# Eight slots of 32 tokens in place of two tiles of 128 in a six-layer local attention

**Profiler page.** One profiled execution on the slowest core, in us unless ns is written; L12 is line 12 of the kernel. 1 busy time (PEld: TensorE's weight loads), 2 busy tenths in 40 slices (PEclk: granted clock), 3 DMA queues, 4 the chain that ended last, 5 costly groups with the idle time before them and its releaser, 6 DMA issues.

```text
span 361.7 us, 6680 instructions; the slowest of 8 cores (352.2 to 361.7 us)
## 1 busy us (share of the span) xinstructions
PE 282.8 (78%) x2475; PEld 186.3 (51%) x2496; DVE 287.0 (79%) x439; ACT 213.8 (59%) x421; POOL 151.1 (42%) x72
## 2 busy tenths in 40 slices
PE   7757876678978599967689956989685899668874
PEld 3534431347833368633378623678333677335763
DVE  1796149998689997599987699976899975999743
ACT  2516426467684576676475855576845767665633
POOL 2794008970055830075810276600558302767000
PEclk9955768799996889987699978699968999686996
DMA  6900000824004734006722018440048230080400
GB/s 177 299 23 0 2 1 17 190 86 103 2 2 93 199 121 103 2 0 150 261 50 56 2 23 199 189 103 4 0 108 265 68 76 2 0 219 16 104 2 7
DMA packets 21151, 30.05 MB, mean 83 GB/s; under 512 B 3200, under 2 KB 11904, under 8 KB 21120
## 3 DMA queue, kind: packets, MB, share of 16 engines
q1 hardware_dynamic: 21120, 29.63, 30.5%
HBM read 17.76 MB, written 0.07 MB: 49 GB/s over the span
## 4 chain that ended last, share of the span: by engine, by line
PE 45%; DVE 34%; issue 11%; ACT 6%; DMA 2%; POOL 0%; SPq 0%; DVEq 0%; ACTq 0%
DVE by_sin L1075 13%; PE ps L607 13%; PE ps L677 6%; PE ps L617 5%; DVE norm L1059 5%; DVE raw L1083 4%; PE ps L635 4%; PE ps L668 3%; PE ps L657 3%; PE ps L703 2%; DVE xmax L972 2%; PE ps L645 2%; DMA mask_u<-mask 2%; PE ps L566 2%; ACT kT L842 2%
## 5 line engine op out<-in xcount | busy, mean ns | idle before, releaser
L463 POOL TENSOR_TENSOR by_cos<-raw,rot_cos 128x1024 f32<-128x1024 f32 x24 | 66.4, 2768 | 147.6 <-ACT raw L816 147.6
L607 PE MATMUL ps<-w_qkv,xs 128*128 128x512 f32 x144 | 96.9, 784 | 7.1 <-DVE xs L1157 4.7
L472 POOL TENSOR_TENSOR by_sin<-by_sin,by_cos 128x1024 f32<-128x1024 f32 x24 | 62.8, 2616 | 25.4 <-DVE by_sin L1075 25.4
L1075 DVE TENSOR_TENSOR by_sin<-raw,rot_sin 128x512 f32<-128x512 f32 x48 | 65.1, 1395 | 4.8 <-ACT raw L816 4.8
L617 PE MATMUL ps<-in_a,raw 128*128 128x128 f32 x192 | 36.0, 319 | 21.3 <-DVE raw L1083 21.3
L617 PEld LDWEIGHTS ps<-in_a,raw 128*128 128x128 f32 x192 | 25.6, 163 | 44.4 <-DVE raw L1083 28.2
L607 PEld LDWEIGHTS ps<-w_qkv,xs 128*128 128x128 f32 x144 | 29.2, 244 | 29.6 <-issue 16.4
L816 ACT COPY raw<-ps 128x512 f32<-128x512 f32 x48 | 27.3, 582 | 24.7 <-PE ps L607 24.6
L1083 DVE TENSOR_TENSOR raw<-by_sin,inv_norm 128x1024 f32<-128x1024 f32 x24 | 37.2, 1549 | 0.2
L635 PE MATMUL ps<-kT,qT 128*32 128x128 f32 (+1 forms) x672 | 25.9, 272 | 12.3 <-ACT kT L842 11.9
L836 ACT COPY qT<-ps 128x512 f32<-128x512 f32 x24 | 14.1, 587 | 30.1 <-PE ps L617 30.1
(11 more groups left out here) (130 smaller groups left out, 455.2 us busy)
## 6 DMA issues: line engine op xcount, KB each, us to landing
v_win<-v_tok SPq DMA_DIRECT2D x84, 128.0 KB, 2.4
w_qkv<-Wqkv SPq DMA_DIRECT2D x18, 512.0 KB, 7.3
w_o<-Wo SPq DMA_DIRECT2D x6, 512.0 KB, 6.3
w<-W SPq DMA_DIRECT2D x6, 341.0 KB, 6.6
w<-W SPq DMA_DIRECT2D x6, 192.0 KB, 7.0
v_win<-v_tok SPq DMA_DIRECT2D x12, 64.0 KB, 2.1
squares<-pack_c SPq DMA_DIRECT2D x1, 704.0 KB, 8.8
probs<-pack_w SPq DMA_DIRECT2D x1, 640.0 KB, 6.6
```

The costliest lines, as they stand in the source:

```text
L463: nc.gpsimd.tensor_tensor(by_cos[:, t, g].rearrange("p (k h d) -> p k h d", k=2, d=HDIM), raw[:, t, g].rearrange("p (k h d) -> p k h d", k ...
L472: nc.gpsimd.tensor_tensor(by_sin[:, t, g], by_sin[:, t, g], by_cos[:, t, g], ALU.add)\
L607: nc.tensor.matmul(ps[:, FILL[i % 2], :], xs[:, tile_cols(t)], w, start=True, stop=True).then_inc(fill_mm, 1)
L1075: nc.vector.tensor_tensor(in_halves(by_sin[:, t, g])[:, :, :, half], in_halves(raw[:, t, g])[:, :, :, 1 - half], table[:, :, :, half].to_b ...
```

**Old kernel.**

| what | value |
|---|---|
| median time of 3 runs | 363.83 us (363.7 to 363.98) |
| the profiled execution's own span | 361.7 us (slowest of 8 cores, 352.2 to 361.7) |
| PE busy | 282.8 us, 78% (2475 matmuls) |
| DVE busy | 287.0 us, 79% |
| ACT busy | 213.8 us, 59% |
| POOL busy | 151.1 us, 42% |
| chain of waits by engine | PE 45%, DVE 34%, issue 11%, ACT 6%, DMA 2% |

**Task.**

```python
for i in range(6):
    x = attn_layer(shift_tokens(x), Wqkv[i], q_scale[i], k_scale[i], Wo[i]) + x
    x = ffn_layer(shift_tokens(x), ln_g[i], ln_b[i], W1[i], b1[i], W2[i], b2[i]) + x
# attn_layer: q, k, v = x @ Wqkv; q, k = l2norm * scale, rotary with a scale by position;
#   sim = q k^T * 8 over the window's own 32 keys and the 32 before; softmax; @ v; @ Wo
# ffn_layer: layernorm; a, gate = xn @ W1 + b1; (a * gelu(gate)) @ W2 + b2
```

**Patch.** The six layers are worked in slots of 32 tokens, in groups of two to five slots. A slot's q and k of a quarter of the heads stand in 32 of the 128 partitions, so four matmuls with 32 weight columns fill a bank. The fills leave out slots that no later layer looks at, and each core's stored tokens begin at slot 2: 8, 8, 7, 6, 6, 6 slots are filled in the six layers. Two groups per layer follow each other with their own banks. Sines, clamp, inverse norms and inverse sums read or write PSUM; the norms' reduction, too. Scores read q and k of 64 partitions without padding; the probabilities are turned in blocks of 32 by DVE; the values stay where they are filled; the weighing gives the turned result at once. The layer norm takes its mean and variance by matmuls with constant matrices. The rotary tables are built layer by layer on POOL, the first behind the cross attention's maxima. Zero matmuls stand at the start and in the last layer; the weight loads are issued in another order. The order of operations comes from a new table of times. Core of the diff:

```diff
...
+FIRST, MIDDLE, LAST = 0, 1, 2
+FILLED = {(layer, g): [list(range(min(layer - 1, 2), 5)), [5, 6, 7]][g - 1] for layer in range(1, DEPTH) for g in (MIDDLE, LAST)}
+FILLED |= {(0, FIRST): [0, 1], (0, MIDDLE): [2, 3, 4], (0, LAST): [5, 6, 7]}
+ASKED = FILLED | {(1, MIDDLE): [1, 2, 3, 4], (2, MIDDLE): [2, 3, 4]}
+MOST = max(len(slots) for slots in FILLED.values())
...
-AFTER_X1 = ["turn_x1", "statistics", "deviation", "normalise", "turn_normed", "feed", "gate_or_up", "load_gelu", "gelus",
-            "load_exp", "inner", "down", "new_x"]
+ORDER = {name: sorted(((STARTS[at] + WHEN[name][KIND[at]][part], at, part) for at in SEQUENCE for part in range(parts(name, at))))
+         for name in WHEN}
+PLACE = {name: {(at, part): n for n, (_, at, part) in enumerate(ORDER[name])} for name in WHEN}
...
             def load_out(layer):
-                wait(sp, y_mm, layer - 1, 1)
+                if layer:
+                    wait_layer(sp, y_mm, layer - 1)
                 sp.dma_start(w_o[:], Wo[layer].rearrange("(c p) d -> p c d", p=P)).then_inc(out_loaded, 16)
 
             def load_ffn(layer):
-                wait(sp, up_mm, layer - 1, 1)
+                if layer >= 2:
+                    wait_layer(sp, x_ready, layer - 2)
+                sp.dma_start(lcol[:, layer % 2], columns[layer]).then_inc(lcol_loaded[layer % 2], 16)
+                if layer:
+                    wait_layer(sp, gate_mm, layer - 1)
+                    wait_layer(sp, up_mm, layer - 1)
                 sp.dma_start(w_1[:], W1[layer]).then_inc(w1_loaded, 16)
-                wait(sp, down_mm, layer - 1, 1)
+                if layer:
+                    wait_layer(sp, down_mm, layer - 1)
                 sp.dma_start(w_2[:], W2[layer].rearrange("(c p) d -> p c d", p=P)).then_inc(w2_loaded, 16)
...
-            for layer in range(DEPTH):
-                move_values(layer, 0)
-                if layer:
-                    load_out(layer)
-                    load_ffn(layer)
+            load_qkv(1)
+            for layer in range(1, DEPTH):
+                load_out(layer)
+                load_ffn(layer)
                 if layer + 1 < DEPTH:
                     load_qkv(layer + 1)
-                move_values(layer, 1)
...
+            def table(layer, which):
+
+                first = FILLED[layer, MIDDLE][0] if layer else 0
+                lo, by = ((C_COS, C_SCALE), (C_SIN, C_SWAPPED))[which]
+                scale = in_c[:, by + QK * layer:by + QK * layer + QK].rearrange("p (o d) -> p o d", o=1)
+                nc.gpsimd.tensor_tensor((rot_cos, rot_sin)[which][:, layer % 2, first:],
+                                        in_c[:, lo + QK * first:lo + QK * SLOTS].rearrange("p (s d) -> p s d", d=QK),
+                                        scale.to_broadcast([P, SLOTS - first, QK]), ALU.mult).then_inc(pool_rot, 1)
...
+            def tables(at, part):
+
+                if at[0]:
+                    wait(pool, cos_done if part == 0 else sin_done, (at[0] - 1, LAST))
+                table(at[0] + 1, part)
+
+            def cosines(at, part):
+
+                layer, slot = at[0], FILLED[at][part]
+                wait(pool, raw_copied, at, part)
+                pool.wait_ge(pool_rot, 2 * layer + 1)
+                table = rot_cos[:, layer % 2, slot, :].rearrange("p (k o d) -> p k o d", k=2, o=1)
+                nc.gpsimd.tensor_tensor(by_cos[:, slot].rearrange("p (k h d) -> p k h d", k=2, d=HDIM),
+                                        raw[:, slot].rearrange("p (k h d) -> p k h d", k=2, d=HDIM),
+                                        table.to_broadcast([P, 2, PER_Q, HDIM]), ALU.mult).then_inc(cos_done.sem, 1)
...
+            def stay_warm(n):
+                for _ in range(n):
+                    nc.tensor.matmul(ps[:, FILL[0], :], still[:, 0:P], still[:], start=True, stop=True)
...
+            def fill(at, part):
+
+                layer, g = at
+                what, slots = fill_items(at)[part]
+                if layer == 0:
+                    pe.wait_ge(x0_ready, 2 if slots[-1] < SLOTS // TILES else 2 * TILES)
+                else:
+                    for other in range(3):
...
                 if n >= 2:
-                    wait_taken(pe, n - 2)
-                if what == "v":
-                    w = w_qkv[:, slot, 2 * INNER:].rearrange("p (h o d) -> p o h d", o=2, d=HDIM)[:, g]
-                else:
-                    w = w_qkv[:, slot, INNER * part + HALFW * g:INNER * part + HALFW * g + HALFW]
-                nc.tensor.matmul(ps[:, FILL[i % 2], :], xs[:, tile_cols(t)], w, start=True, stop=True).then_inc(fill_mm, 1)
...
+                    _, other, i = ORDER["fill"][n - 2]
+                    if fill_items(other)[i][0] == "qk":
+                        wait(pe, sin_done, other, i)
+                    else:
+                        wait(pe, v_copied, other, i - len(FILLED[other]))
+                for column_block in (2,) if what == "v" else (0, 1):
+                    pe.wait_ge(w_loaded[column_block][layer % 2], 16 * (layer // 2 + 1))
+                weights = w_qkv[:, layer % 2].rearrange("p (k q c) -> p k q c", k=3, q=QUARTERS)
+                width = 2 * ROW if what == "qk" else ROW
+                for i, slot in enumerate(slots):
+                    for q in range(QUARTERS):
+                        mm = nc.tensor.matmul(ps[WIN * q:WIN * q + WIN, FILL[n % 2], width * i:width * i + width],
+                                              xs[:, WIN * slot:WIN * slot + WIN],
+                                              weights[:, 0:2, q] if what == "qk" else weights[:, 2, q],
+                                              start=True, stop=True, skip_group_check=True, tile_position=(0, WIN * q))
+                mm.then_inc(fill_mm.sem, 1)
...
+                    nc.tensor.matmul(ps[:, banks[odd], 0:2 * width], ident_bf[:], hidden_keys.to_broadcast([P, 2, width]),
+                                     start=True, stop=False, skip_group_check=True)
+                for w, slot in enumerate(slots):
+                    for pair in range(2):
+                        lo = width * pair + 2 * WIN * w
+                        for q in range(QUARTERS):
+                            for odd in range(2):
+                                rows, cols = slice(HDIM * odd, HDIM * odd + HDIM), slice(WIN * q, WIN * q + WIN)
+                                mm = nc.tensor.matmul(ps[cols, banks[odd], lo:lo + 2 * WIN], qkT[rows, slot + 1, pair, cols],
+                                                      qkT[rows, slot:slot + 2, 2 + pair, cols], start=False, stop=True,
+                                                      skip_group_check=True, tile_position=(HDIM * odd, WIN * q))
+                mm.then_inc(s_mm.sem, 1)
...
+                for pair in range(2):
+                    for slot in range(first - 1, last + 1):
+                        lo, hi = max(slot, first) - first, min(slot + 1, last) - first
+                        keys = WIN * (2 * (slot - first) + 1) if slot >= first else 0
+                        n_cols = WIN * (hi - lo + 1)
+                        col = WIN * n * pair + WIN * lo
+                        for q in range(QUARTERS):
+                            rows = slice(WIN * q, WIN * q + WIN)
+                            for odd in range(2):
+                                d = HDIM * (2 * pair + odd)
+                                mm = nc.tensor.matmul(ps[HDIM * odd:HDIM * odd + HDIM, banks[q], col:col + n_cols],
+                                                      v_row[rows, slot + 1, d:d + HDIM],
+                                                      turned[rows, odd, pair, keys:keys + n_cols],
+                                                      start=(pair == 0 and slot < first), stop=True, skip_group_check=True,
+                                                      tile_position=(WIN * q, HDIM * odd))
+                mm.then_inc(pv_mm.sem, 1)
+
+            def last_layer_zeros(name, at):
+
+                if at[0] == DEPTH - 1:
+                    if name == "out_project":
+                        wait(pe, v_copied, SEQUENCE[-1])
...
+                nc.tensor.matmul(ps[:, ATT[SET[at]][0], T_X1:T_X1 + n], less_mean[:], xs1[:, lo:lo + n], start=True, stop=True)\
+                    .then_inc(x1c_mm.sem, 1)
+
+            def variance(at, _):
+                n = tokens(at)[1]
+                last_layer_zeros("variance", at)
+                wait(pe, squared_x1, at)
+                nc.tensor.matmul(ps[:, ATT[SET[at]][0], T_VAR:T_VAR + n], mean[:], centred2[:, SET[at], 0:n], start=True, stop=True)\
+                    .then_inc(var_mm.sem, 1)
...
             for t in range(TILES):
                 turn_cross_values(t)
             turn_cross(0)
             cross_out(0)
             turn_cross(1)
             cross_out(1)
...
+            run({"fill": fill, "turn_qk": turn_qk, "scores": scores, "values": values, "out_project": out_project,
```

(167 more changed lines are left out.)

852 lines of the change are left out of this document (411 added, 441 removed), and 3 rows, old and new, of the table WHEN.

**After the run.** Run time went down by 11.8%.

The changed kernel takes 321.64 us (median of 4 runs, 319.37 to 324.22) against 363.9 us: ratio 0.8821, 95% interval 0.8785 to 0.8856. It is 42 us faster, and 25 us slower than forecast, outside the range of 281 to 316. Some executions of every kernel here fall into a state that is some per cent slower; the medians are of all runs, the ratios of the undisturbed ones.

What follows compares the result with a forecast made beforehand. Latency and DVE were taken to share the bound. Cross attention 48 us, three early layers 120, three late layers 108, the last group's trailing 17 and output 4 summed to 297 us, range 281 to 316.

Steps and rivals of the forecast that it cites:

- the sines' passes over 512 elements: DVE's sines, read from PSUM: 691 ns instead of 1395 each, 41 passes replacing 48, about 65 us to 30.
- Overlap of small matmuls: Scores and values in a late layer: 448 records take some 15 us of PE; without overlap 49; chance of slower 0.04.
- the first fill: Start of the layers, after cross attention, which was put at 48 us.
- 36 us for a late layer: One group's path through a late layer: 32.5 us of stages plus 3.5 of queueing behind the other group.
- 40 us for each of the three early layers: The three early, fuller layers: 40 us each, 120 in the sum.
- The tail: End of the kernel: last layer at 36 us, last group trailing by 17, output 4.
- the trailing group: Last group at the kernel's end: trails by 17 us.

**Why the direction was right and the size wrong.**

**The main cause of the gain: DVE operands in PSUM.** The forecast said that the sines' passes over 512 elements would fall from 1395 ns to about 691, and the clamp become small; how much of the kernel's gain this would be, it left open. Measured: 679 and 190 ns. With all the operands that the change had put in PSUM back in SBUF, the same kernel took 353.2 us in place of 321.6, so they bear 31.5 us of the 42 us gained; everything else together, the dropped slots and the shorter path of a group among it, is left with about 11 us. The order of operations was the one made for the quick passes, and no run has one made anew for the slow ones, so 31.5 us may be somewhat much. The small factor of a pass counts as much as the large operand: with the inverse norms in SBUF the pass took 1132 ns on average, with them in PSUM 683, and POOL's cosines took 1573 against 1276 ns. The cause is a wait for POOL, not a slow read: with both inputs in SBUF the 146 passes that met no POOL instruction took 676 to 694 ns, and the 149 that found one under way ended 0.55 to 0.57 us after it and took up to 2389 ns; with the factor in PSUM, 140 such passes took 671 to 690 ns. The Trainium skill, "SBUF — State Buffer", section "SBUF: two separate sides", says that a DVE instruction in a 2-port mode or with two SBUF inputs (the latter only against a GpSimd instruction that reads SBUF) and a GpSimd instruction lock each other out: whichever starts first holds the shared ports for the whole instruction. The trace agrees, by these passes.

**Overlap of small matmuls: right, and better than forecast.** The forecast counted some 15 us of PE for the 448 records of scores and values in a late layer, and called the overlap before fourfold. The trace of the kernel before gives more overlap and another sum: a record of 276 ns holds PE for 41 ns, almost sevenfold, and 448 records of 41 ns are 18 us. The change raises scores and values from 1,344 to 2,912 records, and the scores now hold PE for 12 ns per record; the 448 records took 5.7 us of layer 3. A late layer keeps PE busy for 30 to 33 us, where 31 were forecast, but this is luck: the small matmuls take 9 us less than forecast and PE's other work, the fills with 10 to 12 us above all, some 9 to 11 us more.

**Where the 25 us were missed.** The profiled run took 322.4 us, 25.4 more than the 297 forecast. On its slowest core the first fill came at 44.7 us, 3 earlier than forecast; the first three layers took 139 us, 19 more; layers 3 and 4 took 85 us, 13 more; the last layer and the output took 54 us, 3 less.

**A step that failed: 36 us for a late layer.** Layers 3 and 4 take 42 to 43 us on the slowest core. The sum counted PE's matmul time but no instruction supply. PE runs 1,296 instructions per late layer (648 matmuls, 648 weight loads), and they come in blocks of 256 by DMA. Where the stage of small matmuls uses a block up in some 1.5 us, PE stops at the block's end. While 1.5 MB of q, k, v weights for a later layer arrive, the longest stops last 2.2 to 4.1 us by core, and the projection behind the longest ran at half clock, 3.66 us in place of 1.98. Without those loads, PE's instructions being the same, the stops at the same places of its instruction stream were at most 1.9 us, these layers took 37 to 38 us and the kernel 314.3 us. So 7.3 us of the miss of 25 are the late weight loads and what they drag along. That a stop is a wait for instructions shows in two more ways: all stops of over 0.5 us at these places ended 1.2 to 1.6 us after an instruction packet had landed, and with the zero matmuls left out they stayed at the same counts of instructions, multiples of 256 apart, though the operations had moved by six. The stops of up to 1.9 us that remain are in that kernel's 314.3 us; they weren't priced by themselves. The Trainium skill, "Runtime: NRT & Kernel Launch", section "Instruction fetch mechanics", describes the blocks of 16 KiB (256 instructions) and calls the cost of crossing them mostly hidden. The block size agrees with the trace; that it is hidden does not: 8 to 12 us of PE per core stand at such boundaries in the weighing of values alone.

**The step that missed most: 40 us for each of the three early layers.** Three groups run in layer 0, and 8, 8 and 7 slots are filled. In the changed kernel these layers' stretches take 52, 47 and 39 us. With the late loads gone they took 50, 46 and 39 us, and the first fill came at 45.9 us, not 48: 180 us at the end of layer 2 where 168 were forecast. PE alone was busy for 40, 37 and 31 us of them, and the clock granted in the first two was 0.90 and 0.89. The forecast took one round number for all three. What it should have added, PE's work, the low clock or waits, no run separates: none takes a group or a slot out of these layers, so that cause stays open.

**The tail: right in the sum, wrong in its parts.** The forecast had 57 us for the last layer, the trailing group and the output. Without the late loads it was 57.5 (255.0 to 312.5 us); the trailing group follows by 3.6 us, not by 17, but the middle group takes 51 us instead of 36, since both share the engines. Two errors cancel. The zero matmuls matter there: without them the kernel took 326.4 us, 4.7 more, and a stretch of 37 us in the last layer had a granted clock of 0.77 in place of 0.95.

**The balance without the late loads.** 312.5 us in that kernel's profile against 297: 2 us saved ahead of the layers, 14 lost in layers 0 to 2, 3 in layers 3 and 4, 0.5 at the end. The path of 36 us was then nearly right. The two profiles differ by 9.9 us, and by 10 in layers 3 and 4 alone, while the medians of the runs differ by 7.3.

**What stays open.** The price of the dropped slots, and with it what the 11 us left of the gain consist of. With all slots filled the kernel took 402.1 us, but in an order not made for it, and two more filled slots changed the time by less than the interval (325.95 us, ratio 0.8679 to 0.904).

**What to carry to other kernels.**

Where DVE and POOL work side by side, put one input of every DVE pass in PSUM, the small factor that is broadcast as well: look for a line whose mean is 1.6 to 2 times that of others of its size. Its median can look healthy (693 ns beside a mean of 1132), so look at its longest pass, too. When a matmul is cut into many small ones, count instructions as well as columns: divide by 256, look in the trace for stops of PE inside a stage at such distances, and see whether bulk loads are issued just ahead of them. Price each layer by itself before trusting one round number for several.

**What the hardware showed that had not been expected.**

- PE stopped at the counts 2235, 3003, 3771, 5051, 5819, 7099 and 8635 of its instructions, on every core: for up to 1.9 us without the late weight loads, for up to 4.13 us (4.33 without the zero matmuls) behind them. The instruction packet ahead of the 4.13 us stop itself took 0.9 us, and PE started again 1.2 to 1.6 us after such a packet had landed.
- During the stop of 4.13 us the clock fell, and 16 projection records behind it took 3.66 us in place of 1.98.
- The mean of the passes of 512 elements by the inverse norms rose from 683 to 1132 ns when only a factor of 8 values per partition moved from PSUM to SBUF. The passes that met no POOL instruction stayed at 676 to 694 ns; those that found one under way ended 0.55 to 0.57 us after it.
